# Finer dependence names in two attentions, and all repeated weight loads on one queue

## Chip, cores and metric

The kernel runs on the 8 cores of one Trainium2 chip. Each core computes one of the 8 batch rows through the whole model with the same program; the cores exchange nothing. The metric is device time in microseconds of the slowest core. The rows below are of core 1, the slowest of the profiled execution.

## The reference

Two layers, each an attention and a feed-forward network (FFN), each inside layer norms and a residual, on x of 2048 x 1024 per core, float32:

```python
x = x + _layernorm(_L0_attn_ref(_layernorm(x), ...))   # latent attention, causal, 16 heads, 64+32 wide
x = x + _layernorm(_L0_ffn_ref(_layernorm(x), ...))    # 1024 -> 4096 -> 1024, fixed-point weights
x = x + _layernorm(_L1_attn_ref(_layernorm(x), ...))   # 16 heads, 64 wide, no mask
x = x + _layernorm(_L1_ffn_ref(_layernorm(x), ...))    # 1024 -> 4096 -> 1024, ternary weights
```

In layer 0 a head's query is a content part of 64 rows (Qc, a projection) and a rotary part of 32 rows (Qr); its key is a content part (Kc) and a rotary part that all heads share. Scores are clipped, masked causally and put through a softmax. The ternary weights of layer 1 need the mean of |w| over each whole matrix before they can be made.

## The kernel before

Instructions are written engine by engine through `Prog.op` and `Prog.group`. Each names the resources that it reads and writes, as strings. `_compute_waits` looks up the last write of each (and for a write the readers too) and puts a wait in front for each semaphore concerned; the instructions on one engine run in the order in which they were written. Semaphore T counts PE's groups, V those of DVE, Sc those of ACT. A DMA takes one of four semaphores of its queue in turn (LD0 to LD3 for SP, GD0 to GD3 for POOL, ST for ACT, AL for the loads of `mk_alpha`), and before it is issued waits until the DMA four before it on that queue has landed. A wait holds everything behind it on its engine.

**Attention (`emit_attention_head`, both layers).** A head's 2048 queries are worked in two halves of 1024, and each half over the key chunks `kc` of 128. In layer 0 half 0 has the 8 chunks 0 to 7 and half 1 all 16; chunks on the diagonal are narrower. Per item PE computes scores (L462) into a slot of PSUM (psA slots 0 and 1, or half of psB), ACT takes the exponential into `pbuf` (L481), DVE clamps (L485) and masks (L492), and PE multiplies by V (L512), two items behind. The last 8 items of a head are `prod_items`: the projections of the next head's query and key, in the order Qc half 0, Qr half 0, Qc half 1, Qr half 1, `sw(0)`, Kc half 0, `sw(1)`, Kc half 1. Qc and Kc are copied by ACT (L785) straight into `qh` and `kh`. `sw(half)` is the rotation: a matmul with a swap matrix (L815), three DVE instructions on `qraw` (L825, L830, L835), and a DMA on POOL that stores the 32 rows into rows 64 to 96 of `qh` (L839). All pieces of one query buffer have one name, `qh0` or `qh1`, all pieces of a key buffer `kh0` or `kh1`, and every score matmul reads both:

```python
        P.group("tensor", fns, reads=qk_res, writes=pres)       # L465
            P, h, qk_lhsT, qk_rhs, (qres, kres, "v_km"),        # L863
```

So the first scores of a head, which use PSUM slot 0 just left by `sw(1)`, wait for the last write under `qh`, the store of half 1. In layer 1 heads come in pairs; the next pair's projections are extra items of the pair's first head, followed by `pair_bounds`, and its scores start a whole head later.

**FFN (`emit_ffn_matmul_phase`, both layers).** Four blocks `jt` of 512 rows. A block has an up phase of 8 chunks `hg` (each 32 matmuls of L1030 with a 1 MB piece of w1) and a down phase of 16 chunks (each 16 matmuls of L1053 with a 0.5 MB piece of w2). Both weights have two buffers, `w1b0/1` and `w2b0/1`, taken in turn: the load of chunk n waits until PE has finished chunk n-2. In block 0 the pieces are quantized and written to HBM; in blocks 1 to 3 they are loaded again, by L965 and L995, the even chunks on SP's queue and the odd ones on POOL's:

```python
            P.op("sync" if hg % 2 == 0 else "gpsimd",           # L964, L994
```

PSUM `ps_up` holds the up results and also the fourth accumulator of the down phase; after a down phase DVE or ACT evacuates the four accumulators and only then the up results of the next block.

**Means of |w| (`mk_alpha`).** 130 chunks: chunk i loads piece i (256 KB, ACT's queue) and takes the sum of |w| of piece i-2 (L1503); the last two load nothing. They stand on ACT: 32 in the V projection, 12 before each pair of layer-1 heads and 14 before the last pair. `emit_block_ffn1` does what is left, then sums (L1555).

## Time and profile before

| | us |
|---|---|
| timed runs of the kernel | 4986.56 and 5003.99, median 4995.28 |
| profiled execution, its time | 4981.96 |
| its span on core 1 (first to last instruction) | 4980.4 |
| spans of the 8 cores | 4939.9 to 4980.4 |
| TensorE matmul busy (PE) | 3433.4 (69%) |
| DVE, ACT, POOL busy | 1753.1, 1707.5, 138.0 |
| attention of layer 0, in the span | about 243 to 1165 |
| FFN 0, blocks 1 to 3 | about 1655 to 2145 |
| attention of layer 1 | about 2330 to 3905 |
| FFN 1, blocks 1 to 3 | about 4340 to 4930 |

Times in the rows are us from the start of the span. A row of the timeline merges instructions of one kind that follow each other; what stands in brackets at its end is the idle time of its engine before it and what ended that. The granted clock (PEclk) is a share of 2.4 GHz: 0.50 is 1.2 GHz.

### The profile page before, as it was taken

The numbers are of one execution on the slowest core, as the hardware profiler recorded it, in microseconds if no ns is written. First come the engines' busy times: TensorE is split into PE (matmuls) and PEld (weight loads), VectorE is DVE, ScalarE is ACT, GpSimd is POOL, SyncE is SP. The second block draws the span as 40 slices with busy tenths as digits, with TensorE's granted clock in tenths as the row PEclk, the third lists the DMA queues.
The fourth block names the chain that finished last, engine by engine and source line by source line (L and its number), as shares of the span: only waits on it lengthen the run. The fifth ranks groups of instructions, "written<-read, shape, count | busy, mean of one in ns | idle before, by whom it ended". The sixth has DMA issues, their size and how long they took to land.

```text
span 4980.4 us, 49109 instructions; the slowest of 8 cores (4939.9 to 4980.4 us)
## 1 busy us (share of the span) xinstructions
PE 3433.4 (69%) x10539; PEld 1027.0 (21%) x10539; DVE 1753.1 (35%) x2312; ACT 1707.5 (34%) x2110; POOL 138.0 (3%) x200
## 2 busy tenths in 40 slices
PE   2577777775436668636788778878888647687874
PEld 1122222221112223322111111111111122222322
DVE  4355555555632432332213212232231473501011
ACT  3044455442233211221343443434434233032140
POOL 0000000000000000000000000000000000000000
PEclk9666666666668889868555555555555668898997
DMA  3000000001047424322010110110100107622323
GB/s 84 14 5 5 5 5 5 6 5 19 1 127 218 133 88 129 97 55 66 21 32 0 32 32 1 32 28 4 32 10 18 19 1 216 207 72 89 102 68 127
DMA packets 156854, 275.25 MB, mean 55 GB/s; under 512 B 25731, under 2 KB 85555, under 8 KB 156598
## 3 DMA queue, kind: packets, MB, share of 16 engines
q0 software_dynamic: 48768, 103.89, 8.3%
q1 hardware_dynamic: 61990, 92.72, 6.1%
q10 hardware_dynamic: 45840, 75.51, 4.6%
q8 instruction: 127, 2.08, 0.2%
q14 instruction: 129, 1.06, 0.1%
HBM read 237.02 MB, written 41.94 MB: 56 GB/s over the span
## 4 chain that ended last, share of the span: by engine, by line
PE 49%; DVE 16%; DMA 15%; ACT 10%; issue 9%; DVEq 1%; ACTq 0%; SPq 0%; POOLq 0%; POOL 0%
PE psB L512 12%; PE psA L462 9%; PE ps_up L1030 8%; ACT pbuf L481 4%; PE ps_dn L1053 4%; PE psB L462 3%; PE psB L544 3%; PE ps_dn L1650 2%; DVE rrow L525 2%; DMA al_wf<-wdnt 2%; DMA w2b<-w2q_scr 2%; DMA w2b<-wdnq_scr 2%; DMA w2q_scr<-w2b 2%; DMA wdnq_scr<-w2b 2%; DVE pbuf L485 1%
## 5 line engine op out<-in xcount | busy, mean ns | idle before, releaser
L512 PE MATMUL psB<-pbuf,v_km 128*65 128x512 bf16 (+3 forms) x1664 | 800.1, 573 | 200.8 <-ACT pbuf L481 118.3
L525 DVE RECIPROCAL rrow<-psB 1x512 f32<-1x512 f32 x128 | 426.6, 3342 | 867.1 <-PE psB L512 864.9
L481 ACT ACTIVATE pbuf<-psA,negb 128x1024 bf16<-128x1024 f32 x384 | 426.0, 1114 | 399.9 <-PE psB L512 380.5
L1053 PE MATMUL ps_dn<-w2b,hbuf 128*128 128x512 bf16 x1536 | 402.1, 401 | 135.0 <-ACT w2b L1077 35.8
L462 PE MATMUL psA<-qpair,kpair 64*128 64x512 bf16 x768 | 392.4, 617 | 29.7 <-ACT pbuf L481 26.0
L1030 PE MATMUL ps_up<-xqT,w1b 128*128 128x512 bf16 x1024 | 245.7, 403 | 170.7 <-DVE hscr L1189 91.6
L481 ACT ACTIVATE pbuf<-psA,nb 128x1024 bf16<-128x1024 f32 (+7 forms) x288 | 255.6, 895 | 276.6 <-PE psB L512 155.8
L512 PEld LDWEIGHTS psB<-pbuf,v_km 128*65 128x65 bf16 x1664 | 175.9, 143 | 783.5 <-issue 776.8
L462 PE MATMUL psA<-qh,kh 96*128 96x512 bf16 (+3 forms) x496 | 212.4, 520 | 138.2 <-DMA qh<-qraw 81.7
L544 PE MATMUL psB<-rrow,c_ones_f 1*64 1x512 f32 x256 | 205.9, 896 | 88.5 <-DVE scrA L535 77.9
L1030 PE MATMUL ps_up<-xnT,w1b 128*128 128x512 bf16 x1024 | 248.5, 387 | 23.5 <-DVE w1b L1088 18.6
L485 DVE TENSOR_SCALAR pbuf<-pbuf 128x1024 bf16<-128x1024 bf16 (+7 forms) x384 | 131.2, 342 | 347.4 <-ACT pbuf L481 341.6
L1053 PEld LDWEIGHTS ps_dn<-w2b,hbuf 128*128 128x128 bf16 x1536 | 150.5, 102 | 354.1 <-issue 224.0
L1650 PE MATMUL ps_dn<-sqd,c_ones_cf 128*1 128x512 f32 x256 | 133.8, 604 | 74.1 <-ACT sqd L1660 74.1
L317 PE MATMUL tp_pt<-s_identB,tp_ln 128*128 128x128 bf16 x512 | 64.7, 306 | 165.3 <-ACT tp_ln L297 96.3
L481 ACT ACTIVATE pbuf<-psB,negb 128x1024 bf16<-128x1024 f32 x128 | 142.6, 1114 | 103.5 <-PE psB L512 103.5
L1030 PEld LDWEIGHTS ps_up<-xqT,w1b 128*128 128x128 bf16 x1024 | 103.4, 103 | 312.8 <-issue 209.6
L1189 DVE TENSOR_SCALAR hscr<-ps_up,B 128x512 int8<-128x512 f32 x128 | 95.8, 751 | 185.9 <-PE ps_up L1030 185.9
L1053 PE MATMUL ps_up<-w2b,hbuf 128*128 128x512 bf16 x512 | 160.2, 396 | 0.0
L1192 ACT ACTIVATE hbuf<-hscr 128x512 bf16<-128x512 int8 x128 | 80.6, 629 | 186.6 <-DVE hscr L1189 181.9
L1503 ACT ACTIVATE al_wf<-al_wf 128x512 f32<-128x512 f32 x128 | 80.5, 629 | 183.0 <-DMA al_wf<-wupt 97.0
L1640 ACT ACTIVATE hbuf<-ps_up 128x512 bf16<-128x512 f32 x128 | 76.3, 596 | 187.4 <-PE ps_up L1030 174.4
(258 smaller groups left out, 3364.1 us busy)
## 6 DMA issues: line engine op xcount, KB each, us to landing
al_wf<-wupt ACTq DMA_DIRECT2D x64, 256.0 KB, 2.9
al_wf<-wdnt ACTq DMA_DIRECT2D x64, 256.0 KB, 2.9
w1b<-w1q_scr SPq DMA_DIRECT2D x12, 1024.0 KB
w1b<-w1q_scr POOLq DMA_DIRECT2D x12, 1024.0 KB, 6.8
w2b<-w2q_scr SPq DMA_DIRECT2D x24, 512.0 KB
w2b<-w2q_scr POOLq DMA_DIRECT2D x24, 512.0 KB, 4.1
w1b<-wupq_scr SPq DMA_DIRECT2D x12, 1024.0 KB
w1b<-wupq_scr POOLq DMA_DIRECT2D x12, 1024.0 KB, 7.0
```

The costliest lines, as they stand in the source:

```text
L462: fns.append(lambda e, kc=kc, lo=lo, nn=nn, gq=gq, pst=pst: e.matmul(pst[:, lo:lo + nn], qk_lhsT(kc), qk_rhs(gq, nn), start=True, stop=True))
L481: P.op("scalar", lambda e, sc_ap=sc_ap, pb=pb, kw=kw: e.activation(pb, sc_ap, AF.Exp, **kw), reads=pres, sreads=sr, writes=(pbres,))
L485: P.op("vector", lambda e, pb=pb: e.tensor_scalar(pb, pb, clamp[1], clamp[0], ALU.min, ALU.max), reads=(pbres,), writes=(pbres,))
L512: q_start=q_start, lastkc=lastkc: e.matmul(psB[:, gq:gq + nn][0:65, :], v_km[:, kc * (H * 65) + h * 65: kc * (H * 65) + h * 65 + 65], pb[: ...
L525: P.op("vector", lambda e, b=b, rr=rr: e.reciprocal(rr[:], psB[64:65, b * 512:(b + 1) * 512]), reads=(bres,), writes=(f"rrow{b % 2}",))
L544: P.op("tensor", lambda e, b=b, rr=rr: e.matmul(psB[0:64, b * 512:(b + 1) * 512], P.consts["ones_f"][0:1, 0:64], rr[:], start=True, stop=T ...
L1030: e.matmul(ps_up[:, slot * 512:(slot + 1) * 512], w1band[bs][:, k * 512 + hx * 128: k * 512 + hx * 128 + 128], xT[:, k * S + jt * 512: k * ...
L1053: hx=hx, dnp=dnp: e.matmul(dnp[:, n2 * 512:(n2 + 1) * 512], hbuf[:, hc * 512 + qc * 128: hc * 512 + qc * 128 + 128], w2band[bs][:, hx * D ...
L1189: e.tensor_scalar(ii[:], psum_ap, 16.0, B16[:, hc:hc + 1], ALU.mult, ALU.add),
L1192: P.op("scalar", lambda e, ii=ii, hc=hc: e.activation(hbuf[:, hc * 512:(hc + 1) * 512], ii[:], AF.Relu, scale=1.0 / 16.0), reads=(ri,), wr ...
L1503: P.op("scalar", lambda e, f=f, i=i: e.activation(f[:], f[:], AF.Abs, accum_out=A[:, i:i + 1]), reads=(rf, "alphaA"), writes=(rf, "alphaA"))
L1650: P.op("tensor", lambda e, sq=sq, hc=hc, ps_dn0=ps_dn0: e.matmul(ps_dn0[:, 0:512][0:1, :], P.consts["ones_cf"][:], sq[:], start=(hc == 0), ...
```

## The change

It gives the pieces of `qh` and `kh` names of their own: in layer 0 `qh.c0` and `.c1` for Qc by half, `qh.r0` and `.r1` for Qr by half, `kh.c0` and `.c1` for Kc, `kh.r` for the shared rotary key; in layer 1 one name for each half of `qpair` and `kpair`. A score group names what it reads by half and key chunk. It puts all loads of blocks 1 to 3 of both FFNs on POOL's queue. It takes two chunks of `mk_alpha` from the last pair; `emit_block_ffn1` does them. It drops an HBM tensor that nothing used.

```diff
-        P.group("tensor", fns, reads=qk_res, writes=pres)
+        P.group("tensor", fns, reads=qk_res(kc, half), writes=pres)
...
-            reads=("kr_b",), writes=(f"kh{i}",), dma=True)
+            reads=("kr_b",), writes=(f"kh{i}.r",), dma=True)
...
-                        qres, half)
+                        f"{qres}.c{half}", half)
...
-                        kres, half)
+                        f"{kres}.c{half}", half)
...
-                    reads=(f"qrw{half}",), writes=(qres,), dma=True)
+                    reads=(f"qrw{half}",), writes=(f"{qres}.r{half}",),
+                    dma=True)
...
+        def qk_res(kc, half, qres=qres, kres=kres, hb=hb):
+            return (f"{qres}.c{half}", f"{qres}.r{half}",
+                    f"{kres}.c{kc // 8}", f"kh{hb}.r", "v_km")
...
-            P.op("sync" if hg % 2 == 0 else "gpsimd",
-                 lambda e, hg=hg, bs=bs: e.dma_start(
+            P.op("gpsimd", lambda e, hg=hg, bs=bs: e.dma_start(
...
-            for _ in range(12 if j < 7 else 14):
+            for _ in range(12):
...
+            def qk_res(kc, half, bs=bs):
+                return (f"qpair{bs}.{half}", f"kpair{bs}.{kc // 8}", "v_km")
...
-    r2_hbm = P.nc.dram_tensor("r2_scr", [512], F32, kind="Internal").ap()
```

The order on PE stays as it was; its waits change. PE before, at the end of head 2 and the start of head 3 (L773 is the last projection, L462 the first scores):

```order
L773 MATMUL psA<-c_kvb,w_ukb 64x512 [waits GD2,T,V]
L773 MATMUL psA<-c_kvb,w_ukb 64x512 x3
L462 MATMUL psA<-qh1,kh1 128x512 [waits GD1,Sc,T,V]
L462 MATMUL psA<-qh1,kh1 128x512
L462 MATMUL psA<-qh1,kh1 128x384 [waits GD1,Sc,T,V]
L462 MATMUL psA<-qh1,kh1 128x512
L462 MATMUL psB<-qh1,kh1 128x256 [waits GD1,Sc,T,V]
L462 MATMUL psB<-qh1,kh1 128x512
```

The same place after the change:

```order
L773 MATMUL psA<-c_kvb,w_ukb 64x512 [waits GD2,T,V]
L773 MATMUL psA<-c_kvb,w_ukb 64x512 x3
L462 MATMUL psA<-qh1,kh1 128x512 [waits GD0,Sc,T,V]
L462 MATMUL psA<-qh1,kh1 128x512
L462 MATMUL psA<-qh1,kh1 128x384 [waits GD0,Sc,T,V]
L462 MATMUL psA<-qh1,kh1 128x512
L462 MATMUL psB<-qh1,kh1 128x256 [waits GD0,Sc,T,V]
L462 MATMUL psB<-qh1,kh1 128x512
```

GD1 was here the semaphore of the store of half 1, GD0 is that of the store of half 0 and, in this head, of the shared rotary key. In 288 of the 384 score groups of layer 0 the key's semaphore is another one than the store's, and the group has five waits in place of four.

POOL before, the stores of heads 2 and 3 and around:

```order
L839 DMA qh0<-qraw 32x1024 [waits Sc,V,GD1]
L839 DMA qh0<-qraw 32x1024 [waits GD1,V,GD2]
L600 DMA attn<-astage 64x2048 [waits V,GD3]
L839 DMA qh1<-qraw 32x1024 [waits Sc,V,GD0]
L839 DMA qh1<-qraw 32x1024 [waits GD0,V,GD1]
L839 DMA qh0<-qraw 32x1024 [waits Sc,V,GD2]
L839 DMA qh0<-qraw 32x1024 [waits GD2,V,GD3]
```

After:

```order
L839 DMA qh0<-qraw 32x1024 [waits GD1,T,V]
L839 DMA qh0<-qraw 32x1024 [waits GD2,T,V]
L600 DMA attn<-astage 64x2048 [waits V,GD3]
L839 DMA qh1<-qraw 32x1024 [waits GD3,T,V,GD0]
L839 DMA qh1<-qraw 32x1024 [waits GD0,T,V,GD1]
L839 DMA qh0<-qraw 32x1024 [waits GD1,T,V,GD2]
L839 DMA qh0<-qraw 32x1024 [waits GD2,T,V,GD3]
```

The store of half 1 waited for the store of half 0 (GD0 in the fourth row); that wait is now the one for the semaphore's turn, at the end of the list.

POOL before, at the start of block 1 of FFN 0 (wqf is the staging buffer of block 0):

```order
L1006 DMA wqf1<-w2t 128x1024 [waits LD3,V,GD1]
L965 DMA w1b1<-w1q_scr 128x8x512 [waits ST3,Sc,T,GD2]
L965 DMA w1b1<-w1q_scr 128x8x512 [waits GD2,ST3,T,GD3]
L965 DMA w1b1<-w1q_scr 128x8x512 [waits GD3,ST3,T,GD0]
L965 DMA w1b1<-w1q_scr 128x8x512 [waits GD0,ST3,T,GD1]
L995 DMA w2b1<-w2q_scr 128x2x1024 [waits ST3,Sc,T,GD2]
L995 DMA w2b1<-w2q_scr 128x2x1024 [waits GD2,ST3,T,GD3]
L995 DMA w2b1<-w2q_scr 128x2x1024 [waits GD3,ST3,T,GD0]
L995 DMA w2b1<-w2q_scr 128x2x1024 [waits GD0,ST3,T,GD1]
```

SP before, at the same place:

```order
L1006 DMA wqf0<-w2t 128x1024 [waits GD3,V,LD0]
L965 DMA w1b0<-w1q_scr 128x8x512 [waits ST2,ST3,Sc,T,LD1]
L965 DMA w1b0<-w1q_scr 128x8x512 [waits LD1,ST3,T,LD2]
L965 DMA w1b0<-w1q_scr 128x8x512 [waits LD2,ST3,T,LD3]
L965 DMA w1b0<-w1q_scr 128x8x512 [waits LD3,ST3,T,LD0]
L995 DMA w2b0<-w2q_scr 128x2x1024 [waits ST2,ST3,Sc,T,LD1]
L995 DMA w2b0<-w2q_scr 128x2x1024 [waits LD1,ST3,T,LD2]
```

POOL after:

```order
L1009 DMA wqf1<-w2t 128x1024 [waits LD3,V,GD1]
L969 DMA w1b0<-w1q_scr 128x8x512 [waits ST2,ST3,Sc,T,GD2]
L969 DMA w1b1<-w1q_scr 128x8x512 [waits ST3,Sc,T,GD3]
L969 DMA w1b0<-w1q_scr 128x8x512 [waits GD2,ST3,T,GD0]
L969 DMA w1b1<-w1q_scr 128x8x512 [waits GD3,ST3,T,GD1]
L969 DMA w1b0<-w1q_scr 128x8x512 [waits GD0,ST3,T,GD2]
L969 DMA w1b1<-w1q_scr 128x8x512 [waits GD1,ST3,T,GD3]
L969 DMA w1b0<-w1q_scr 128x8x512 [waits GD2,ST3,T,GD0]
L969 DMA w1b1<-w1q_scr 128x8x512 [waits GD3,ST3,T,GD1]
L998 DMA w2b0<-w2q_scr 128x2x1024 [waits ST2,ST3,Sc,T,GD2]
L998 DMA w2b1<-w2q_scr 128x2x1024 [waits ST3,Sc,T,GD3]
L998 DMA w2b0<-w2q_scr 128x2x1024 [waits GD2,ST3,T,GD0]
```

SP after, which goes on with the biases of layer 1 (qb, kb, vb):

```order
L1009 DMA wqf1<-w2t 128x1024 [waits GD2,V,LD3]
L1009 DMA wqf0<-w2t 128x1024 [waits GD3,V,LD0]
L1214 DMA qb8_r<-qb 8x128 [waits T,V,Sc,LD0,LD1,LD2,LD3,GD0,GD1,GD2,GD3,ST0,ST1,ST2,ST3]
L1214 DMA kbp_r<-kb 8x128 [waits LD2]
L1231 DMA VBC_row<-vb 1x1024 [waits T,V,Sc,LD0,LD1,LD2,LD3,GD0,GD1,GD2,GD3,ST0,ST1,ST2,ST3]
```

The 72 loads that stood on SP stand between POOL's own, each in front of the load of the following chunk; nothing else is on POOL in these blocks.

## Rows read from the trace of the kernel before

**Rows 1.** Who PE waits for, longest first, in 243 to 1165 us (attention of layer 0).
```profile
PE psA L462 <- DMA qh<-qraw: 81.7, 16, 6.0
PE psB L512 <- DVE pbuf L492: 69.2, 122, 2.2
```

**Rows 2.** Timeline at the start of head 3: start, duration, engine, line, names, [idle before <-releaser].
```profile
414.03 0.50 POOL L839 DMA_DIRECT2D qh<-qraw  x1 [53.97 <-DVE attn L551]
414.72 1.21 DVE L830 TENSOR_TENSOR qraw<-psA,s_sig 32x1024 bf16<-32x1024 f32 x1
...
416.04 0.68 DVE L835 TENSOR_TENSOR qraw<-ropes,qraw 32x1024 bf16<-32x1024 bf16 x1
417.33 0.50 POOL L839 DMA_DIRECT2D qh<-qraw  x1 [2.79 <-DVE qraw L835]
...
419.64 1.76 PE L462 MATMUL psA<-qh,kh 96*128 96x512 bf16 x4 [4.98 <-DMA qh<-qraw]
```

**Rows 3.** Chain that ended last, same place, in order of time: start, us, what.
```profile
402.28 0.14 issue
...
417.33 1.86 DMA qh<-qraw
419.19 0.45 issue
```

**Rows 4.** Busy time by stretch around it: stretch, length, PE, PEld, DVE, ACT, POOL, PEclk, DMA.
```profile
402.00:410.80 8.80, 7.76 (x29) 2.39 (x29) 8.15 (x8) 6.46 (x9) 0.00 (x0) 1.00 0.00 0
410.80:414.70 3.90, 3.50 (x7) 0.65 (x6) 3.61 (x5) 0.00 (x0) 0.50 (x1) 0.50 0.00 0
...
424.00:451.80 27.80, 22.33 (x50) 6.33 (x49) 13.50 (x23) 13.01 (x16) 0.00 (x0) 0.50 0.00 1
```

**Rows 5.** Who PE waits for in 1655 to 2145 us (feed-forward 0, blocks 1 to 3).
```profile
PE ps_up L1030 <- DVE hscr L1189: 91.6, 3, 30.7
PE ps_dn L1053 <- DMA w2b<-w2q_scr: 34.9, 23, 3.4
PE ps_up L1030 <- DMA w1b<-w1q_scr: 8.2, 6, 2.1
```

**Rows 6.** Who PE waits for in 4340 to 4930 us (feed-forward 1, blocks 1 to 3).
```profile
PE ps_dn L1650 <- ACT sqd L1660: 63.7, 6, 20.6
PE ps_dn L1053 <- DMA w2b<-wdnq_scr: 35.4, 24, 4.3
```

**Rows 7.** Timeline of PE and POOL in the last down phase.
```profile
4879.03 0.71 POOL L995 DMA_DIRECT2D w2b<-wdnq_scr  x1 [7.63 <-PE ps_dn L1053]
...
4883.15 1.46 PE L1053 MATMUL ps_dn<-w2b,hbuf 128*128 128x512 bf16 x6 [1.24 <-DMA w2b<-wdnq_scr]
...
4886.60 1.46 PE L1053 MATMUL ps_dn<-w2b,hbuf 128*128 128x512 bf16 x6
4887.36 0.72 POOL L995 DMA_DIRECT2D w2b<-wdnq_scr  x1 [7.62 <-PE ps_dn L1053]
```

**Rows 8.** Timeline of SP's queue, same phase.
```profile
4882.04 0.36 SPq L995 DMA_DIRECT2D w2b<-wdnq_scr  x1
```

**Rows 9.** Tile w2b in 1655 to 2146 us: POOL's loads, issue to landing.
```profile
DMA to landing us min/median/max: 3.7/4.1/7.7
```

**Rows 10.** Tile w1b in 1655 to 2146 us: POOL's loads, issue to landing.
```profile
DMA to landing us min/median/max: 5.9/6.4/8.1
```

**Rows 11.** Timeline of PE at a late load, feed-forward 1, block 1.
```profile
4518.43 2.72 PE L1053 MATMUL ps_dn<-w2b,hbuf 128*128 128x512 bf16 x6 [4.32 <-DMA w2b<-wdnq_scr]
...
4524.55 1.46 PE L1053 MATMUL ps_dn<-w2b,hbuf 128*128 128x512 bf16 x6
```

**Rows 12.** Chain at the end of the last burst of L1503, in order of time.
```profile
3747.22 2.66 DMA al_wf<-wdnt
...
3750.74 1.01 ACT pbuf L481
```

**Rows 13.** Chain before feed-forward 1, in order of time.
```profile
4074.15 4.96 issue
```

More of the change, by code:

```diff
@@ L860, in qk_rhs @@
             return qht[:, lo:lo + width]
+        def qk_res(kc, half, qres=qres, kres=kres, hb=hb):
+            return (f"{qres}.c{half}", f"{qres}.r{half}",
+                    f"{kres}.c{kc // 8}", f"kh{hb}.r", "v_km")
         emit_attention_head(
-            P, h, qk_lhsT, qk_rhs, (qres, kres, "v_km"),
+            P, h, qk_lhsT, qk_rhs, qk_res,
             v_km, attn, psA, psB, pbuf, causal=True, exp_scale=EXP_SCALE,
@@ L963, in load_w1_band @@
         if not first:
-            P.op("sync" if hg % 2 == 0 else "gpsimd",
-                 lambda e, hg=hg, bs=bs: e.dma_start(
-                     out=w1band[bs][:].rearrange("p (k m) -> p k m", m=512),
-                     in_=w1_hbm[:, hg * 512:(hg + 1) * 512].rearrange(
-                         "(k p) m -> p k m", p=128)),
-                 reads=("w1q_hbm",), writes=(f"w1b{bs}",), dma=True)
+            P.op("gpsimd", lambda e, hg=hg, bs=bs: e.dma_start(
+                out=w1band[bs][:].rearrange("p (k m) -> p k m", m=512),
+                in_=w1_hbm[:, hg * 512:(hg + 1) * 512].rearrange(
+                    "(k p) m -> p k m", p=128)),
+                reads=("w1q_hbm",), writes=(f"w1b{bs}",), dma=True)
             return
@@ L993, in load_w2_chunk @@
         if not first:
-            P.op("sync" if hg % 2 == 0 else "gpsimd",
-                 lambda e, hg=hg, bs=bs: e.dma_start(
-                     out=w2band[bs][:].rearrange("p (k m) -> p k m", m=D),
-                     in_=w2_hbm[hg * 256:(hg + 1) * 256, :].rearrange(
-                         "(k p) m -> p k m", p=128)),
-                 reads=("w2q_hbm",), writes=(f"w2b{bs}",), dma=True)
+            P.op("gpsimd", lambda e, hg=hg, bs=bs: e.dma_start(
+                out=w2band[bs][:].rearrange("p (k m) -> p k m", m=D),
+                in_=w2_hbm[hg * 256:(hg + 1) * 256, :].rearrange(
+                    "(k p) m -> p k m", p=128)),
+                reads=("w2q_hbm",), writes=(f"w2b{bs}",), dma=True)
             return
@@ L1371, in proj @@
             return {"mm": mm, "post": post}
-        q0 = proj(qwb[bs], f"qwb{bs}", qpair_b[bs], f"qpair{bs}", 0.125,
+        q0 = proj(qwb[bs], f"qwb{bs}", qpair_b[bs], f"qpair{bs}.0", 0.125,
                   qb8, "qb8", 0)
-        q1 = proj(qwb[bs], f"qwb{bs}", qpair_b[bs], f"qpair{bs}", 0.125,
+        q1 = proj(qwb[bs], f"qwb{bs}", qpair_b[bs], f"qpair{bs}.1", 0.125,
                   qb8, "qb8", 1)
-        k0 = proj(kwb[bs], f"kwb{bs}", kpair_b[bs], f"kpair{bs}", 1.0,
+        k0 = proj(kwb[bs], f"kwb{bs}", kpair_b[bs], f"kpair{bs}.0", 1.0,
                   kbp, "kbp", 0)
-        k1 = proj(kwb[bs], f"kwb{bs}", kpair_b[bs], f"kpair{bs}", 1.0,
+        k1 = proj(kwb[bs], f"kwb{bs}", kpair_b[bs], f"kpair{bs}.1", 1.0,
                   kbp, "kbp", 1)
@@ L1385, in pair_bounds @@
         qpair, kpair = qpair_b[bs], kpair_b[bs]
-        qpr, kpr = f"qpair{bs}", f"kpair{bs}"
+        qpr = (f"qpair{bs}.0", f"qpair{bs}.1")
+        kpr = (f"kpair{bs}.0", f"kpair{bs}.1")
         bsq = pbuf
@@ L1391, in pair_bounds @@
                  e.tensor_tensor(bsq[:], srcp[:], srcp[:], ALU.mult),
-                 reads=(sres,), writes=BSQR)
+                 reads=sres, writes=BSQR)
             fns = []
@@ L1426, in emit_block_l1 @@
         qpair, kpair = qpair_b[bs], kpair_b[bs]
-        qpr, kpr = f"qpair{bs}", f"kpair{bs}"
         if "alpha" in hw:
-            for _ in range(12 if j < 7 else 14):
+            for _ in range(12):
                 hw["alpha"]["chunk"]()
@@ L1441, in qk_rhs @@
                 return qpair[base:base + 64, lo:lo + width]
+            def qk_res(kc, half, bs=bs):
+                return (f"qpair{bs}.{half}", f"kpair{bs}.{kc // 8}", "v_km")
             extra = pair_prod_items(j + 1) if (hh == 0 and j + 1 < 8) else ()
             emit_attention_head(
-                P, h, qk_lhsT, qk_rhs, (qpr, kpr), v_km, attn,
+                P, h, qk_lhsT, qk_rhs, qk_res, v_km, attn,
                 psA, psB, pbuf, causal=False, exp_scale=1.0,
```

## The prediction

> **What bounds the kernel now.** No engine bounds the whole; each stage has its own limit, so the waits of PE were read stage by stage, and for each wait that the change touches the timeline and the chain beside it. Three stages matter.
>
> In the attention of layer 0 PE's longest wait of its own kind is for the store of the rotated query: 81.7 us in 16 waits, one per head, 5.1 us each [rows 1]. The reader is to see in the timeline what it hangs on [rows 2]. The store of half 0 is issued at 414.03, then DVE rotates half 1 (L830, L835, done at 416.72), the store of half 1 is issued at 417.33, and only then, at 419.64, come the first scores of head 3. The chain says the same: 1.86 us of DMA, 0.45 us of PE's own waits, then PE [rows 3]. Yet the first eight items of a head read half 0 alone, which was stored 3.30 us earlier.
>
> In the FFN blocks 1 to 3 PE waits for the loads of w2 for 34.9 and 35.4 us, in 47 waits, and for those of w1 for 8.2 us in FFN 0 [rows 5, 6]; FFN 1 has no row for w1. The timeline shows whose loads these are [rows 7, 8]. POOL issues the load of an odd chunk at 4879.03 and PE starts on it at 4883.15, after 1.24 us idle. SP issues that of the next, even chunk at 4882.04 and PE starts on it at 4886.60 with no idle time. So the odd chunks, on POOL, set the pace. Their loop closes: 4.12 us from issue to first matmul, 3.45 us of matmuls to 4886.60, 0.76 us to the next issue at 4887.36, together 8.33 us for a pair in which PE works 6.9.
>
> Third, the last pair of layer 1 begins with 14 pieces of L1503 on ACT, and the softmax waits behind them [rows 12].
>
> **The change, part by part.**
>
> *Names in layer 0.* The first score group now waits for the store of half 0. Nothing about that store moves: issue 414.03, 1.86 to land, so 415.89. From landing to the matmul PE took 0.45 us with four waits behind each other, against 0.14 us where it is released through one [rows 3]: 0.10 us for each further wait. Most heads have a fifth wait now, so the first scores start at 415.89 + 0.45 + 0.10 = 416.44 instead of 419.64: 3.2 us. What is late next is PSUM slot 0: DVE has read it when L830 ends, at 415.93 [rows 2], 0.04 us after the landing and on a wait that PE takes later in the same list, so it costs 0.1 us at most. L835 and the second store come after the start; half 1 needs them eight items later. The projections and their copies are not touched. 16 heads x 3.2 = **-51 us**. Bounds: -55 (the longest of the 16 waits is 6.0 against a mean of 5.1) and 0, if something further on in the head takes it back.
>
> *The fifth wait.* 288 score groups get one more, 288 x 0.10 = 29 us of PE's sequencer. In the wide items matmuls queue up behind one another and hide it; in the narrow ones PE waits for DVE's mask anyway (69.2 us in 122 waits [rows 1]), and the scores stand in front of that wait. Bounds 0 and +29; I take **+5**, near the hidden end.
>
> *Names in layer 1.* A pair's projections end a whole head before its first scores, and all names there are written by DVE, so one wait on V stands where one stood: 0.
>
> *Loads on POOL.* In a down phase the even chunks' loop gets the odd ones' delays: 4.12 + 3.45 + 0.76 = 8.33 us. Two loops of 8.33 us, a chunk apart, fit into each other and PE still needs 6.9 of it, so the mean does not move. What goes is the slack of the even loads: 4.56 us between issue and first matmul, at no wait. Now the later of two loads sets each pair. Their landings have 3.7, 4.1 and 7.7 us as least, median and most [rows 9]; I take half of the 0.4 us between least and median for 7 pairs x 6 phases = 42 pairs: +8. In the up phases of FFN 0 POOL's landings have 5.9, 6.4, 8.1 [rows 10] against 32 matmuls of a chunk (6.9 us), and waits are 8.2 us now; 9 pairs at 0.2 more: +2. FFN 1's up phases have none to lose. Together **+10**. Bounds: every load at 3.7 instead of 4.1, -0.4 x 42 = -17; every load longer by half of the 2.3 us that a second 0.5 MB costs (6.4 less 4.1), because the earlier one is still in flight in the same queue, 1.15 x 42 = +48.
>
> Queued behind the waiting instruction on POOL are only loads of later chunks. Two kinds are held back by it. The first w1 load of a block stands behind the w2 load of chunk 15, about one chunk later than on SP. If it is late, PE loses nothing, since right after starting that block it waits 30.5 us (91.6 in 3) for DVE, which evacuates the accumulators first [rows 5]; in FFN 1 the same place waits up to 20.6 us for ACT [rows 6]. The first w2 load of a down phase now stands behind the w1 load of chunk 7, where POOL's own first one stood before, two chunks of the up phase ahead of its use. SP is left empty, and nobody waits for it.
>
> *Two pieces of L1503.* The burst of the last pair ends when a load issued at 3747.22 has landed (2.66 us) and been summed; the softmax starts at 3750.74 [rows 12]. Without the last two pieces it can start shortly after that issue: **-3**, bounds -3.5 and -1.5. They come back ahead of FFN 1, 0.86 us each (3749.88 to 3750.74), 1.7 us, beside a stretch of 4.96 us in which PE works through its own barriers [rows 13]: 0, or 1.7 if ACT is as late as PE. The dropped HBM tensor was never used: 0.
>
> Sum: -51 + 5 + 10 - 3 = **-39 us**. The profiled execution took 4981.96 (span 4980.4 and 1.6 around it) and would take 4943. The median of the timed runs is 13.3 us above that execution, so I predict **4956 us**, 0.8% faster. Its own range is 4925 to 4985, from the bounds of the extra waits and the loads, not all at their worst together.
>
> **The clock, by the Trainium skill.** The granted clock is 1.00 (2.4 GHz) until 410.8, then 0.50 (1.2 GHz), and it stays at 0.50 through the 27.80 us from 424 on, in which PE is busy for 22.33 [rows 4]. It had fallen in 410.8 to 414.7, with PE busy for 3.50 of 3.90 us, before the wait that the change shortens. The Trainium skill, "TensorE: Matmul & The Clock Gate", section "Part 1: The HAM clock gate", has it that idleness throttles the array's clock and sustained matmuls release it. By that rule a shorter wait could keep 2.4 GHz into the next head. The rows of this case speak against it, since the clock falls while PE works and 27.80 us of work do not lift it.
>
> **Rivals.**
> - *The queue stretches the loads (slower).* Place: every w2 load in the six down phases. A load is issued 0.76 us after its chunk while the other's is still under way, now in the same queue. From 0.93 us more landing on (39 / 42, that is from 5.0 us) the gain is gone. With 1.6 more it is 42 x 1.6 = 67, and waits near 3 us begin to cost clock: after a wait of 4.32 us a chunk took 6.12 us (4518.43 to 4524.55) instead of 3.45 [rows 11]; 2.7 us in a third of the pairs is 38. Then -51 + 5 - 3 + 2 + 67 + 38 = +58: 5053. For it: landings up to 7.7. Against: SP's load already overlaps POOL's today, and the overlap is 0.6 of 4.1 us.
> - *Half of the start's gain comes back inside the head*, as longer waits for DVE's mask or for a PSUM slot: -25 instead of -51: 4982. Against: PE is busy for four fifths of the wide stretch and starts it earlier.
> - *The fifth wait is exposed everywhere*: +29 instead of +5: 4980. For it: 0.10 us each is seen; against: it stands before other waits.
> - *The faster clock lasts into half 0.* Half 0 has 12 score and 12 value matmuls, 9216 columns, that is 18 matmuls of 512; at 1.2 GHz PE takes 22.33 / 50 = 0.45 us for one, at 2.4 half: 18 x 0.22 = 4 us per head, -64: 4892. Against: [rows 4] above.
>
> **How the numbers follow.** Forecast 0.68, stretched loads 0.11, half of the gain 0.08, exposed waits 0.07, clock 0.06. 2% (100 us) is about what a measurement of this kernel can tell from no change; the forecast and two rivals lie within it. Faster by over 2% (under 4895) is most of the clock case: 0.05. Slower by over 2% (over 5095) needs the loads stretched by two us or more: 0.03. Within: 0.92. The range 4908 to 5000 holds the forecast and the two small rivals and leaves out the clock case and most of the stretched loads.
>
> **What would show it.** Right: PE's waits for the store in layer 0 fall from 81.7 to about 30 us (it still waits for half 0's), the second store is issued before or while the first scores run, and the layer's stretch is 46 us shorter. PE's waits for w2 stay at 70 to 85 us, now with even chunks among them, and POOL's landings stay near 4.1. Wrong: landings of 5 us and more in the down phases; first scores that start no earlier than 419 in head 3; a granted clock of 1.00 in the first items of a head; scores of the narrow items that start later after their release than before.

## The result, and the profile after

The changed kernel takes 4921.78 us (median of 11 runs, 4915.11 to 4937.33) against 4980.68 for the kernel before (median of 10, 4968.95 to 5003.99). The ratio is 0.9875 with a 95% interval of 0.9858 to 0.9892: 1.25% or 59 us faster. Forecast were 39 us less and 4956 us. The profiled execution took 4935.41 us; its slowest core is now core 7, which the rows of after show. One of the six runs of the layer-0 names alone, 4968.77 us, had a die at a lower granted clock (0.68 to 0.69 in the mean) and is left out of every median, ratio and mean below. Each stage was also measured on all eight cores of a profiled execution: an attention from the first to the last score matmul, a phase of an FFN from its first to its last matmul, block 0 as the sum of its up and its down phase. The means over the cores are, in us:

| stage | before | after | names of layer 0 only | loads on POOL only | query names only |
|---|---|---|---|---|---|
| attention of layer 0 | 912.5 | 861.1 | 861.0 | 912.3 | 860.3 |
| FFN 0, block 0 (up and down) | 218.4 | 222.1 | 216.7 | 219.3 | 216.3 |
| FFN 0, up phases of blocks 1 to 3 | 271.7 | 273.9 | 271.7 | 272.5 | 271.8 |
| FFN 0, down phases of blocks 1 to 3 | 209.1 | 209.1 | 207.4 | 210.7 | 207.6 |
| attention of layer 1 | 1530.1 | 1527.4 | 1529.9 | 1528.0 | 1529.2 |
| FFN 1, block 0 | 192.0 | 186.2 | 191.5 | 183.0 | 191.6 |
| FFN 1, up phases of blocks 1 to 3 | 328.7 | 328.3 | 328.0 | 328.8 | 332.0 |
| FFN 1, down phases of blocks 1 to 3 | 212.8 | 212.3 | 214.4 | 212.6 | 214.4 |
| span, mean of the cores | 4963.0 | 4908.7 | 4904.6 | 4953.5 | 4905.6 |

Block 0 scatters by several us from run to run; the attention of layer 0 hardly does (its eight cores lie between 859.3 and 864.5 after). The gain is there: 51.4 us. The stretch begins with the first scores of head 0, so it holds the starts of heads 1 to 15 alone.

The page of after, its span, the score group of layer 0 and the loads (KB each, median us from issue to landing; all are POOL's now):

```profile
span 4933.8 us, 49407 instructions; the slowest of 8 cores (4879.2 to 4933.8 us)
...
L462 PE MATMUL psA<-qh,kh 96*128 96x512 bf16 (+3 forms) x496 | 210.1, 515 | 88.3 <-ACT pbuf L481 52.5
...
w1b<-w1q_scr POOLq DMA_DIRECT2D x24, 1024.0 KB, 6.2
w2b<-w2q_scr POOLq DMA_DIRECT2D x48, 512.0 KB, 4.0
w1b<-wupq_scr POOLq DMA_DIRECT2D x24, 1024.0 KB, 5.9
w2b<-wdnq_scr POOLq DMA_DIRECT2D x48, 512.0 KB, 3.8
```

Who PE waits for in layer 0's attention (245 to 1107 us), which answers to [rows 1]; columns as there (us, times, longest):

```profile
PE psB L512 <- DVE pbuf L492: 62.0, 106, 2.2
PE psA L462 <- ACT pbuf L481: 52.5, 33, 1.9
PE psA L462 <- DVE qraw L830: 28.9, 15, 2.7
```

The row of the store, 81.7 us in 16 waits, is gone. In its place stands one of 28.9 us in 15, for L830: at the head's start the PSUM slot that L830 has read comes free at about the time at which the store of half 0 lands (0.01 us after it in head 3 below, 0.05 in the median of 128 starts), so the wait now bears its name. The timeline of head 3 answers to [rows 2]:

```profile
407.36 0.50 POOL L839 DMA_DIRECT2D qh<-qraw  x1 [49.53 <-DVE attn L551]
408.05 1.21 DVE L830 TENSOR_TENSOR qraw<-psA,s_sig 32x1024 bf16<-32x1024 f32 x1
...
409.37 0.68 DVE L835 TENSOR_TENSOR qraw<-ropes,qraw 32x1024 bf16<-32x1024 bf16 x1
409.70 1.76 PE L462 MATMUL psA<-qh,kh 96*128 96x512 bf16 x4 [1.71 <-DVE qraw L830]
...
410.65 0.50 POOL L839 DMA_DIRECT2D qh<-qraw  x1 [2.79 <-DVE qraw L835]
```

The scores start 2.34 us after the first store is issued (5.61 before), ahead of the second store. From one head's first scores to the next head's are 54.73 us in the mean of the cores, 58.16 before: 3.43 less, and 15 times that is the 51.4.

The granted clock at that place, which answers to [rows 4] (stretch, length, busy PE, PEld, DVE, ACT, POOL, then PEclk and DMA):

```profile
405.00:409.70 4.70, 2.12 (x5) 0.56 (x5) 4.39 (x6) 1.02 (x1) 0.50 (x1) 0.50 0.07 17
409.70:413.00 3.30, 2.41 (x7) 0.72 (x8) 1.01 (x4) 2.01 (x2) 0.50 (x1) 0.50 0.09 20
413.00:441.00 28.00, 22.62 (x51) 6.49 (x52) 13.83 (x25) 12.56 (x15) 0.00 (x0) 0.50 0.00 0
```

It is 0.50, 1.2 GHz, before the start and in the 31.3 us from the first scores on, as before the change.

PE's waits for the loads in blocks 1 to 3, FFN 0 (1613 to 2111) and then FFN 1 (4299 to 4883), which answer to [rows 5, 6]:

```profile
PE ps_dn L1056 <- DMA w2b<-w2q_scr: 27.7, 22, 4.1
...
PE ps_up L1033 <- DMA w1b<-w1q_scr: 4.0, 2, 2.1
...
PE ps_dn L1056 <- DMA w2b<-wdnq_scr: 31.1, 25, 2.9
```

Over the eight cores the two w2 rows together went from 70.2 to 62.6 us in the mean (sums of the rows divided by 8), and from 48 waits to 54. The landings of w2 in the same two stretches, which answer to [rows 9]:

```profile
DMA to landing us min/median/max: 3.7/4.0/8.5
...
DMA to landing us min/median/max: 3.6/3.8/7.1
```

A piece of the last down phase, for [rows 7]:

```profile
4841.82 0.72 POOL L998 DMA_DIRECT2D w2b<-wdnq_scr  x1 [4.21 <-PE ps_dn L1056]
...
4845.28 0.70 POOL L998 DMA_DIRECT2D w2b<-wdnq_scr  x1 [2.75 <-PE ps_up L1056]
4845.89 1.46 PE L1056 MATMUL ps_dn<-w2b,hbuf 128*128 128x512 bf16 x6 [1.22 <-DMA w2b<-wdnq_scr]
...
4849.43 1.46 PE L1056 MATMUL ps_dn<-w2b,hbuf 128*128 128x512 bf16 x6
4850.11 0.72 POOL L998 DMA_DIRECT2D w2b<-wdnq_scr  x1 [4.12 <-PE ps_dn L1056]
...
4854.08 1.46 PE L1056 MATMUL ps_dn<-w2b,hbuf 128*128 128x512 bf16 x6 [1.03 <-DMA w2b<-wdnq_scr]
```

Here one chunk of a pair waits about 1 us, the other hardly at all, and the pair takes 8.19 us (4845.89 to 4854.08). That is this piece, not the rule: over the eight cores, in the down phases of which every record is kept (36 of 48, chunks 4 to 15), PE's mean idle time ahead of a chunk was 1.7 us for an odd chunk and none for an even one before; after, it is 0.6 to 0.9 us for either. The same wait is shared, not lengthened.

### The profile page after: what moved, and what is told of

Read it like the earlier page. It is cut to its first block, busy times and chain, and to the rows that moved or that the text cites. A ratio compares the mean times of both kernels' runs of the same rounds, so it can differ in the third digit from the quotient of the medians.

```text
span 4933.8 us, 49407 instructions; the slowest of 8 cores (4879.2 to 4933.8 us)
## 1 busy us (share of the span) xinstructions
PE 3470.1 (70%) x10539; PEld 1029.7 (21%) x10539; DVE 1752.6 (36%) x2312; ACT 1706.9 (35%) x2110; POOL 193.5 (4%) x272
## 4 chain that ended last, share of the span: by engine, by line
PE 50%; DVE 16%; DMA 14%; ACT 10%; issue 9%; DVEq 1%; ACTq 0%; POOLq 0%; SPq 0%
PE psB L512 13%; PE psA L462 9%; PE ps_up L1033 9%; ACT pbuf L481 4%; PE ps_dn L1056 4%; PE psB L462 3%; PE psB L544 2%; PE ps_dn L1655 2%; DVE rrow L525 2%; DMA w2q_scr<-w2b 2%; DMA w2b<-wdnq_scr 2%; DMA al_wf<-wdnt 2%; DMA wdnq_scr<-w2b 2%; DMA w2b<-w2q_scr 2%; DVE pbuf L485 1%
## 5 line engine op out<-in xcount | busy, mean ns | idle before, releaser
L1056 PE MATMUL ps_dn<-w2b,hbuf 128*128 128x512 bf16 x1536 | 412.3, 408 | 130.7 <-ACT w2b L1080 38.5
L462 PE MATMUL psA<-qpair,kpair 64*128 64x512 bf16 x768 | 392.4, 617 | 29.7 <-ACT pbuf L481 26.0
L1033 PE MATMUL ps_up<-xqT,w1b 128*128 128x512 bf16 x1024 | 257.4, 417 | 165.1 <-DVE hscr L1192 91.9
L462 PE MATMUL psA<-qh,kh 96*128 96x512 bf16 (+3 forms) x496 | 210.1, 515 | 88.3 <-ACT pbuf L481 52.5
L481 ACT ACTIVATE pbuf<-psB,negb 128x1024 bf16<-128x1024 f32 x128 | 142.6, 1114 | 102.3 <-PE psB L512 102.3
```

The lines of the kernel that those rows point to most:

```text
L462: fns.append(lambda e, kc=kc, lo=lo, nn=nn, gq=gq, pst=pst: e.matmul(pst[:, lo:lo + nn], qk_lhsT(kc), qk_rhs(gq, nn), start=True, stop=True))
L481: P.op("scalar", lambda e, sc_ap=sc_ap, pb=pb, kw=kw: e.activation(pb, sc_ap, AF.Exp, **kw), reads=pres, sreads=sr, writes=(pbres,))
L1033: e.matmul(ps_up[:, slot * 512:(slot + 1) * 512], w1band[bs][:, k * 512 + hx * 128: k * 512 + hx * 128 + 128], xT[:, k * S + jt * 512: k * ...
L1056: hx=hx, dnp=dnp: e.matmul(dnp[:, n2 * 512:(n2 + 1) * 512], hbuf[:, hc * 512 + qc * 128: hc * 512 + qc * 128 + 128], w2band[bs][:, hx * D ...
```

## The experiments

Ratios are against the kernel before on the same chip. "Mean of the cores" is the mean of the eight spans, over the timed runs: it scatters less than the slowest core. It is 4958.0 us for the kernel before (17 runs) and 4902.0 for the changed one (12): 56.0 less. In the two later rounds of runs the kernel before has 4957.8 and 4961.2, so a difference of some 3 us between rounds says nothing.

### The names of layer 0 alone

```diff
-        P.group("tensor", fns, reads=qk_res, writes=pres)
+        P.group("tensor", fns, reads=qk_res(kc, half), writes=pres)
...
+            return (f"{qres}.c{half}", f"{qres}.r{half}",
+                    f"{kres}.c{kc // 8}", f"kh{hb}.r", "v_km")
```

> The kernel before with the names of layer 0 alone (query and key split by half; loads, layer 1 and L1503 as before). Theory: the changed kernel gained about 51 us here (mean over the cores of the layer-0 stretch 912.5 to 861.1), so this one takes 51 less than before, ratio 0.9898, and the rest of the 59 to 62 us is in the other parts. Rival A, the names give all of it because the shorter wait also helps what follows: 60 less, ratio 0.988. Rival B, the loads on one queue give a good part and the names only the 46 forecast: ratio 0.9908.

4930.09 us, ratio 0.9910 (0.9882 to 0.9938). The layer-0 stretch is 861.0, as after the whole change, so the names alone give the 51.5 us there. The mean of the cores is 44.9 less than before in the timed runs and 58 less in the profiled one; the interval holds the 51, and rival A's 60 is just outside it. It holds rival B's 46 too; what speaks against rival B is the stretch, and that the loads alone gain nothing (below).

### Only the query's names split

```diff
-                    reads=(f"qrw{half}",), writes=(qres,), dma=True)
+                    reads=(f"qrw{half}",), writes=(f"{qres}.r{half}",),
+                    dma=True)
...
+            return (f"{qres}.c{half}", f"{qres}.r{half}",
+                    kres, "v_km")
```

> The kernel before with the query's names alone split by half; the key keeps one name, so a score group has four waits as before and none has five. Theory: the store of half 1 was the only thing that held the first scores, and the fifth wait costs nothing: the same as with both split, 51 less than before, within 3 us. Rival A, the fifth wait costs the 5 us forecast or more: 5 to 29 us faster than with both split. Rival B, the copy of Kc's half 1 on ACT takes the store's place in the wait: up to 1 us per head lost, 16 us slower than with both split.

4920.45 us, ratio 0.9886 (0.9864 to 0.9909), layer-0 stretch 860.3. The query's names do it all; the split of the key's adds nothing, and rival B falls. The timed runs lie 11 us below those with both split (mean of the cores 4901.9 and 4913.1), a size that rival A allows. But the stretch that holds all 288 fifth waits differs by 0.7 us, so this is no price of the waits; no other stage has different code, and what made those few runs differ stays open.

### The fifth wait taken away

```diff
-                    f"{kres}.c{kc // 8}", f"kh{hb}.r", "v_km")
+                     f"{kres}.c{kc // 8}", "v_km")
+            return names + ((f"kh{hb}.r",) if h < 2 and kc == 0 else ())
```

> The changed kernel with the name of the shared rotary key read only in the first groups of heads 0 and 1, so that 285 of its 288 score groups with five waits have four again. Theory: a fifth wait costs nothing, since PE's matmuls are paced by 427 ns each and the wait is taken beside them: layer-0 stretch 861 in the mean over the cores, ratio 0.9875 as the changed kernel. Rival A, the 5 us of the prediction: stretch 856, ratio 0.9865. Rival B, exposed at 0.10 us each: stretch 832, ratio 0.982.

4915.97 us, ratio 0.9878 (0.9851 to 0.9904), layer-0 stretch 861.2 against 861.1. The theory holds. The interval does not part it from rival A (0.9865), the stretch does: rival A wanted 856, rival B 832. Where a fifth wait can be seen is the head's start. PE's waits stand there one behind another, 0.10 to 0.11 us apart. Before the change, at all 128 starts of the eight cores, four of them follow the landing of the store that they wait for, and the first score comes 0.453 us after it (median). After the change four follow it at 80 starts, again with 0.453 us, and five at 48, with 0.558. So the price of 0.10 us a wait is real where PE stands idle, in 6 of 16 heads, 0.6 us in all; in the rest of the 288 groups nothing of it shows.

### The loads on POOL alone

```diff
-            P.op("sync" if hg % 2 == 0 else "gpsimd",
+            P.op("gpsimd",
```

> The kernel before with all repeated loads of both FFNs on POOL's queue and nothing else. The prediction has +10 us (ratio 1.002). Theory after the result: landings do not change (3.8 to 4.0 against 4.1 us), the phases of blocks 1 to 3 differ by +1.7 us in the mean over the cores, so 0, ratio 0.999 to 1.001. Rival: PE's waits for w2 fell by 7 us in the mean, and this is a gain of 7 to 12, ratio 0.9976 to 0.9986.

4972.36 us, ratio 0.9999 (0.9979 to 1.0020). The mean of the cores is 2.8 less (4955.2, 12 runs). The twelve phases of blocks 1 to 3 add up to 1024.6 us against 1022.3, so the theory of no difference holds. The forecast's +10 lies at the edge of the interval and the rival's 7 us of gain just inside it; the stages show neither.

### The loads on SP

```diff
-            P.op("gpsimd", lambda e, hg=hg, bs=bs: e.dma_start(
+            P.op("sync", lambda e, hg=hg, bs=bs: e.dma_start(
```

> The changed kernel with the 144 repeated loads on SP's queue in place of POOL's. Theory: what sets the down phases is the loop of issue, landing and first matmul; on SP the issue comes 0.13 us after a chunk is finished, on POOL 0.6 to 0.76, so a pair's loop falls from 8.33 to about 7.5 us against 6.9 of PE's work, and of PE's 63 us of waits for w2 about 25 stay: 38 less than the changed kernel, ratio to before 0.980. Rival A, the landing is what counts and it lengthens with two loads in one queue of SP: the same as the changed kernel, 0.9875. Rival B, the queue does not matter since both share the memory: 0.9875 with waits for w2 at 60.

4877.85 us, ratio 0.9806 (0.9773 to 0.9838), in the mean of the cores 43 less than the changed kernel. Both rivals fall. The down phases of blocks 1 to 3 are 62.8 us each in FFN 0 and 64.4 in FFN 1, against 69.7 and 70.8. One of each FFN, after the change and then here:

```profile
1705.60:1776.90 71.30, 58.27 (x257) 24.68 (x255) 0.75 (x1) 0.74 (x2) 11.71 (x16) 0.98 0.41 127
...
4814.00:4883.00 69.00, 59.37 (x257) 24.34 (x256) 0.16 (x1) 0.00 (x0) 9.94 (x14) 0.97 0.35 107
```

```profile
1695.70:1759.00 63.30, 57.38 (x257) 24.02 (x255) 0.75 (x1) 0.74 (x2) 0.00 (x0) 1.00 0.43 144
...
4752.00:4817.00 65.00, 59.47 (x257) 24.75 (x256) 0.16 (x1) 0.00 (x0) 0.00 (x0) 0.96 0.35 114
```

PE is busy about as long at about the same clock; the gaps have shrunk, by (69.7 - 62.8) / 16 = 0.43 us a chunk in FFN 0 and 0.40 in FFN 1, which is 0.86 and 0.80 us a pair. A load whose buffer's last chunk ended at 4789.25, and its first matmul:

```profile
4788.66 0.59 PE L1056 MATMUL ps_up<-w2b,hbuf 128*128 128x512 bf16 x2
4789.40 0.36 SPq L998 DMA_DIRECT2D w2b<-wdnq_scr  x1
4793.36 1.46 PE L1056 MATMUL ps_dn<-w2b,hbuf 128*128 128x512 bf16 x6
```

Over the chunks for which PE waits (all cores, medians) the loop has two parts that are shorter. From the end of the chunk to the issue POOL takes 0.60 us and SP 0.13. From the issue to the first matmul it is 4.32 us on POOL and 3.91 on SP in FFN 0, 4.21 and 3.88 in FFN 1. Together a load is 0.88 and 0.80 us sooner, and since each of the two buffers goes once around its loop per pair, this is what a pair gains. The Trainium skill, "DMA: Bandwidth & Descriptors", section "Specifications", puts the first byte of a transfer at about 1 us on GpSimd's path and about 0.6 on that of SyncE and ScalarE; by that a load on SP would be 0.4 us earlier from its issue on (an estimate). The measured 0.41 and 0.33 behind the issue agree with it; the 0.47 ahead of the issue is another part, as the theory had it.

### A third buffer for w2

```diff
+    w2buf = [w2band[0][:], w2band[1][:], wqf[0][:, 0:1024].bitcast(BF16)]
...
-            bs = hg % 2
+            bs = hg % 2 if jt == 0 else hg % 3
             load_w2_chunk(hg, bs, jt == 0)
```

> The changed kernel with a third buffer for the pieces of w2 in blocks 1 to 3 (it lies in a staging buffer of block 0 that is free by then); loads stay on POOL's queue. Theory: the 63 us of PE's waits for w2 are the latency of issue, landing and first matmul against two chunks of work; with three buffers there are 3.45 us more, and nearly all of the waits go: 55 to 60 less than the changed kernel, ratio 0.9760, down phases of 60 to 61 us in place of 69 to 71. Rival, the queue or the memory is the bound, two loads in flight land later (5 us and more instead of 4) and the waits stay: 0.9875.

4835.2 us, ratio 0.9719 (0.9690 to 0.9747): 86 us less than the changed kernel in the mean of the cores. The down phases take 55.5 us in FFN 0 and 57.6 in FFN 1, and of PE's waits for w2 one of 0.4 us is left on all eight cores. The same two phases, core 6:

```profile
1690.80:1746.30 55.50, 55.20 (x252) 24.94 (x255) 0.75 (x1) 0.77 (x2) 11.04 (x15) 1.00 0.50 160
...
4724.80:4782.80 58.00, 57.73 (x252) 25.57 (x257) 0.16 (x1) 0.00 (x0) 9.27 (x13) 0.96 0.36 119
```

PE is busy throughout. The rival falls: the median landing stays 4.1 us while the queue moves 160 GB/s in place of 127 in FFN 0. The mean landing does grow there, from 4.5 to 5.0 us, but behind three buffers PE does not feel it. The gain is more than the 63 us of named waits, so the two-buffer loop cost PE some 20 us more than its waits by name say.

### The first two loads of w1 after block 0

The rows that led to this one are of the kernel before, at the end of FFN 1's block 0 (SPq and ACTq are queues):

```profile
4320.06 17.87 ACTq L1013 DMA_DIRECT2D wdnq_scr<-w2b  x4
...
4322.26 0.38 SPq L965 DMA_DIRECT2D w1b<-wupq_scr  x1
...
4324.24 0.90 POOL L965 DMA_DIRECT2D w1b<-wupq_scr  x1 [0.16 <-issue]
...
4334.38 0.69 DVE L1088 TENSOR_SCALAR w2b<-wqi 128x1024 bf16<-128x1024 int8 x1 [6.92 <-DMA wdnq_scr<-w2b]
...
4336.68 2.72 PE L1053 MATMUL ps_dn<-w2b,hbuf 128*128 128x512 bf16 x6 [5.52 <-DVE w2b L1088]
```

The loads of w1 for block 1 are issued 17 to 19 us before the phase ends, beside the stores of the last pieces of w2; DVE waits 6.92 us for such a store, and PE 5.52 for DVE.

```diff
+            late = [P.dep("ps_dn2")] if jt == 1 and hg < 2 else ()
+            load_w1_band(hg, bs, jt == 0, late)
```

> The changed kernel, but the first two loads of w1 in block 1 of either FFN (1 MB each) wait until PE has finished the down phase of block 0. Theory: these two loads slow the stores of the last pieces of w2 in block 0, and PE's waits of 4 us near the end of that phase hang on those stores; their place in the queue is why the changed kernel gained 4 us in block 0 of FFN 1 and lost 2 to 3 in that of FFN 0. With them later the end of both down phases is free: FFN 0's down phase of block 0 from 102 to 96, FFN 1's from 90 to 88 or less, and since PE waits 20 to 30 us for DVE or ACT at the start of block 1 the loads are still hidden: 6 to 8 less, ratio 0.9862. Rival, the waits at that place are DVE's and ACT's own work: no difference in the down phases, and if the loads are not hidden 10 us more in the up phase of block 1.

4905.83 us, ratio 0.9854 (0.9825 to 0.9882), 17 us less than the changed kernel in the mean of the cores: more than expected. The down phase of block 0 falls from 102.3 to 92.7 in FFN 0 and from 90.1 to 88.3 in FFN 1; the whole of FFN 0 from 713.3 to 700.2. Both phases on core 7, after the change and then here:

```profile
1506.50:1611.60 105.10, 70.56 (x256) 27.26 (x256) 20.11 (x29) 31.69 (x30) 10.91 (x16) 0.84 0.78 245
4200.30:4297.20 96.90, 69.48 (x256) 26.80 (x256) 40.94 (x60) 0.00 (x0) 9.20 (x16) 0.86 0.81 266
```

```profile
1500.40:1592.30 91.90, 67.90 (x256) 26.52 (x256) 20.09 (x29) 31.69 (x30) 8.93 (x14) 0.87 0.79 257
4171.70:4260.30 88.60, 67.18 (x256) 26.51 (x256) 41.14 (x60) 0.00 (x0) 7.40 (x14) 0.87 0.81 267
```

DVE's and ACT's own work is the same, and PE's gaps are shorter, as the theory has it. The waits for the stores themselves have shrunk, in FFN 0's phase on core 7 (after the change, then here):

```profile
ACT w2b L1080 <- DMA w2q_scr<-w2b: 24.5, 4, 8.0
```

```profile
ACT w2b L1082 <- DMA w2q_scr<-w2b: 5.1, 1, 5.1
```

Block 1 then starts with a wait of 7.66 us for w1, which delays nothing in the sum:

```profile
1592.40 1.79 POOL L969 DMA_DIRECT2D w1b<-w1q_scr  x2 [11.43 <-PE ps_up L1058]
...
1599.93 5.41 PE L1035 MATMUL ps_up<-xqT,w1b 128*128 128x512 bf16 x16 [7.66 <-DMA w1b<-w1q_scr]
```

It also fits block 0 in the table. In five kernels with the loads on POOL at their old place the down phase of block 0 takes 101.2 us in FFN 0 and 90.7 in FFN 1, in three with them on both queues 98.4 and 93.9: the queue seems to move the collision, and the two sides cancel.

### No wait made twice

```diff
+        for sn, v in waits:
+            if seen.get(sn, 0) < v:
+                seen[sn] = v
+                out.append((sn, v))
```

> The changed kernel with every wait left out, on all engines, that the same engine has already made for the same or a later count of the same semaphore (in layer 0 a score group keeps one or two waits of five). Theory: a wait costs 0.10 us only where PE has run dry and takes a list of waits after its release, that is at the 16 head starts and in the some 120 narrow items of layer 0, and little in layer 1: 136 x 0.3 = 40 us less in the layer-0 stretch at most, 10 at least, as in the wide items nothing is gained. Ratio 0.979 to 0.985. Rival, PE's sequencer reads the list ahead and nothing is gained anywhere: 0.9875. Rival, the list is paid everywhere: 288 x 0.3 = 86 in layer 0 alone, under 0.970.

4875.59 us, ratio 0.9796 (0.9766 to 0.9825): the size was met and its place was not. The layer-0 stretch is 861.1, to a tenth that of the changed kernel, although most score groups inside a head keep one or two waits of four or five. The 128 starts all keep four and take 0.453 us, so at the place where a wait was seen to cost something only the fifth went. What it gained lies elsewhere: 22.4 us in the attention of layer 1, 7.3 in the down phase of FFN 0's block 0, 5 ahead of FFN 1 and 5 in its first up phase. Of the 22.4, some 7 to 11 are the eight bursts of L1503 on ACT (181.7 us in all; 188.2 to 192.9 in five kernels with the same pieces and all waits); the rest stays open. PE's waits in layer 0 (core 1, lines 12 higher) are no shorter in sum either: those at the starts fell from 28.1 us in 15 waits on the same core after the change, but the row of the mask has grown from 62.4 us in 109:

```profile
PE psB L524 <- DVE pbuf L504: 79.8, 141, 2.7
...
PE psA L474 <- DVE qraw L842: 24.7, 13, 2.7
```

### The projections in another order

```diff
-        return [qc(0), qr(0), qc(1), qr(1), sw(0), kc_(0), sw(1), kc_(1)]
+        return [qr(0), qr(1), qc(0), sw(0), kc_(0), sw(1), qc(1), kc_(1)]
```

> The changed kernel with the projections of the next head in another order: Qr half 0, Qr half 1, Qc half 0, sw(0), Kc half 0, sw(1), Qc half 1, Kc half 1, so that both rotations are one and two pieces earlier on PE. Theory: since the change a head starts when DVE lets it, whose row of work from the first reciprocal of the head before to the end of the second rotation is 13.1 us long whatever the order of the projections; only the one multiplication and the slot's reader move, so 0.5 to 0.9 us per head: layer-0 stretch 847 to 853 in place of 861. Rival, the store still sets the start and comes several us earlier: 2.5 us and more per head, stretch under 825. Rival, nothing or slower, since the copies of Qc and Kc half 1 on ACT are now late: 861 or more.

4921.63 us, ratio 0.9883 (0.9855 to 0.9910), layer-0 stretch 861.2: no gain, as the last rival said. Its reason, late copies on ACT, does not show: PE waits for a copy once in layer 0 of core 1, for 0.9 us. One head's start on core 1:

```profile
404.18 0.50 POOL L839 DMA_DIRECT2D qh<-qraw  x1 [49.42 <-DVE attn L551]
...
406.68 0.98 PE L462 MATMUL psA<-qh,kh 96*128 96x512 bf16 x4 [1.87 <-DMA qh<-qraw]
407.42 2.01 ACT L481 ACTIVATE pbuf<-psA,nb 128x1024 bf16<-128x1024 f32 x2 [1.45 <-PE psA L462]
```

The start is earlier: from the first reciprocal of blocks 2 and 3 to the next head's first scores are 12.22 us in the mean (13.16 after the change, 16.40 before). But from the reciprocal of blocks 0 and 1 to that of blocks 2 and 3 the head now takes 26.35 in place of 25.33. So 0.94 us are won at the start and 1.02 lost in the wide half; why that half grew was not tried. One thing differs in it: the granted clock is 1.00 for 8.7 us of the wide half in the mean, 9.9 after the change.

### What adds up

The third buffer, the later loads and no wait twice together, with the three edits shown above:

> The changed kernel with three things together that each gained by itself: the third buffer for w2, the first two loads of w1 after the down phase of block 0, and no wait made twice. If they add up by the means over the cores (86, 17 and some 40 of the 50 for the waits, whose 7 us in the down phase of block 0 are the same as the second's) this is 140 less than the changed kernel: ratio 0.960. Rival, the waits' gain hangs on the same stalls as the other two: 103 to 110 less, 0.966.

4807.34 us, ratio 0.9657 (0.9631 to 0.9683), 124 less than the changed kernel in the mean of the cores: between theory and rival. The same with the loads on SP, by the edit shown there:

> The same three with the repeated loads on SP's queue. Theory: with three buffers PE no longer waits for w2, so the queue's latency, worth 43 us with two buffers, is worth only the waits for w1 in FFN 0's up phases: 0 to 6 less than the same on POOL. Rival, the queue matters by itself (POOL's issue, or the memory port that it uses): 20 to 40 less.

4772.37 us, ratio 0.9584 (0.9562 to 0.9607), 4.2% faster than the kernel before. It is 19 less than on POOL in the mean of the cores; the two FFNs hold 14 of it, 7 each, more than the 0 to 6 of the theory: the up phases of FFN 0's blocks 2 and 3 fall from 90.5 to 88.1, and FFN 1's down phases from 58.9 to 57.6.

## Why the prediction was right and wrong

**What failed are sizes.** The path was right; three terms of the sum were not: the +10 for the loads, the +5 for the fifth wait and the 13.3 that were added for the level.

**The mechanism in layer 0 and its size were right.** The names were to give 16 x 3.2 = 51 us. To the first scores from the reciprocal that starts DVE's work at the end of a head are 16.40 us before and 13.16 after; the difference is the 3.2 of the working. That the stretch shows 51.4 is in part chance: it holds 15 starts, at 3.43 us from head to head. The start of head 0, ahead of it, is 2.7 us earlier after its first store is issued (5.18 before, 2.45 after), so the names gave some 54. The waits at the start were to fall from 81.7 to about 30 us and are 28.9, under the name of the slot that L830 reads; its reading ends 0.05 us after the landing in the median, so it costs next to nothing, as said. Nothing of it came back inside the head, so the rival with half of the gain falls; the reordering shows that this can happen.

**The fifth wait was mis-sized: +5 became 0.** The price of "0.10 us for each further wait" was right (0.558 against 0.453 us at the starts). The step that failed is that some of the 288 x 0.10 would come through inside the heads: +5, taken between two bounds with no row behind it. Taking the wait away moves the layer-0 stretch by 0.1 us. And "most heads have a fifth wait now" holds for the groups, but at the starts only 6 of 16 pay for it.

**The loads were mis-sized: +10 became about 0.** That two loops of 8.33 us fit into each other and the mean doesn't move was right: the down phases add up to 421.4 us after and 421.9 before. The step that failed is the next one, "now the later of two loads sets each pair", at 0.2 us in 42 pairs: a pair has the same wait as before, shared between its chunks. The waits by name even fell by 7.6 us, to 62.6, below the 70 to 85 that were to show the forecast right. The stretched landings did not come (medians 4.0 and 3.8 against 4.1); with a third buffer landings overlap far more and their median is still 4.1, which takes most of the ground from that rival.

**Where PE was to lose nothing, it does.** Of the first w1 load of a block the prediction looked only at who waits for it. It is the stores beside it that feel it; the two FFNs cancel here (block 0: 3.7 us more and 5.8 less), but moved out of the way it is worth 17 us, with the change's other parts as they are.

**Two pieces of L1503: right.** The last burst shrank from 25.6 to 21.9 us in the mean of the cores, -3.7 for -3. Layer 1's attention fell by 2.7, which alone would be scatter (1528.0 with the loads alone, where nothing of it changed); but four kernels with the 14 pieces have 1528.0 to 1530.1 and six with 12 have 1522.5 to 1527.4, in the mean 3.2 less. Neither this nor the names of layer 1, which came with it, was run alone.

**The clock: right.** It is at 0.50 before the start and in the 28.00 us with 22.62 of them busy that come a little later. The Trainium skill, "TensorE: Matmul & The Clock Gate", section "Part 1: The HAM clock gate", has it that idleness throttles the array and sustained matmuls release it; this stretch of the trace does not agree, for 28.00 us of matmuls with gaps leave it at 0.50. In the reordered kernel the first four score matmuls ran in 0.98 us instead of 1.76, and the layer was no faster for it.

**The level.** 13.3 us were added for the median of the two runs then at hand. Ten runs have a median of 4980.68, 1.3 us below the profiled execution. So of the 34 us between 4956 and 4922, 14.6 are this, 15 the two mis-sized terms, and the other 5 are smaller than what the slowest core scatters by; some 3 of them are the 54 in place of 51. The mean of the cores, which does not hang on the level, fell by 56 where the sum had 39. The result lies in the range, 3 us below the forecast's own.

## What to carry to other kernels

When a consumer reads a part of a tile, the dependence must name that part; what it is worth can be read from the chain, as the time from the part's own landing to the start. The load loop here, which closes through two buffers, is paced by latency and not by bandwidth: the queue with the faster start takes off what it saves per load once in each pair of chunks, and a third buffer in space that is free by then takes off all of it. Before a wait is given a price, ask whether the engine stands idle where the wait is taken. Ask of a prefetch not only who waits for it, but which transfers run beside it.

## What was not expected of the hardware

- Of two queues with the same 0.5 MB loads, SP's closes the loop of a load 0.80 to 0.88 us sooner than POOL's, 0.47 of it ahead of the issue, and takes 0.40 to 0.43 us off a chunk; with the loads of w1 this was worth 43 us. Sharing both queues or using POOL's alone are alike (ratio 0.9999).
- Two loads of 1 MB were issued beside stores of w2, and DVE waited 6.92 us for one of the stores. With the loads later, ACT's waits for such stores fell from 24.5 to 5.1 us in FFN 0's block 0 (core 7).
- One wait more costs 0.105 us at a start where PE stands idle (0.558 against 0.453). Inside the heads it makes no difference to the layer-0 stretch (861.1 both times) whether every score group has four or five waits or most have one or two.
